# Rotary partner halves of the keys: carried by four transfers inside SBUF for each head pair instead of made by a second product

## The chip, the cores and the metric

The kernel runs on one core of a Trainium2 chip. The metric is the device time in microseconds of one launch. The engines are named as the profile names them: PE (TensorE, with its weight loads as PEld), DVE (VectorE), ACT (ScalarE), POOL (GpSimd) and SP (SyncE, which here only issues DMAs).

## The reference

A decoder of two layers is computed for 8 sequences of 256 tokens with 128 features, and a context of 512 tokens each. The part that the change touches is the first layer's cross-attention. Keys are made from the normalized context and rotated; 16 heads of 64 features attend from the tokens to the context.

```
def apply_rope(x, cos, sin):
    d2 = x.shape[-1] // 2
    x1, x2 = (x[..., :d2], x[..., d2:])
    return jnp.concatenate([x1 * cos - x2 * sin, x2 * cos + x1 * sin], axis=-1)
...
q = (lat @ Wq).reshape(b, n, HEADS, DHEAD).transpose(0, 2, 1, 3)
kv = ctx @ Wkv
...
k = apply_rope(k, cos[None, None], sin[None, None])
attn = jnp.einsum('bhnd,bhsd->bhns', q, k) * scale
attn = jnp.clip(attn, -11.0, 11.0)
attn = jax.nn.softmax(attn, axis=-1)
out = jnp.einsum('bhns,bhsd->bhnd', attn, v)
```

Before it stands a self-attention with a local window, behind it a ternary feed-forward layer, a recurrence over 256 steps, a linear attention and an 8-bit feed-forward layer.

## The kernel before, in words

The five engines each have a program of their own, written out by hand, and meet on semaphores; there is no planner. The cross-attention runs over 8 batches of 8 head pairs (p0 to p7 here). A pair holds two heads: 128 partitions are 2 heads x 64 features, and the 512 context tokens lie along the free dimension. Beside the cross-attention of batch b, the self-attention of batch b + 1 runs in 48 slots, six for each pair; the last batch has no such work beside it.

Keys are made two pairs ahead. In pair p, TensorE makes "keys a", the product of the key weights and the context (`prep_keys`, through `split_mm`, L1429 to L1431, three matmuls of 128 x 512), and later "keys b", the same product with weights whose 32-column halves are swapped (`wkx_s`), so that each row's rotary partner lies on the row's own partition. VectorE multiplies them from the PSUM bank, `k_cos` by the cosines (L1092) and `k_sin` by the signed sines (L1094), and GpSimd adds both into `kr` (`rotate`, L640), one of two buffers. `k_cos` and `k_sin` have one buffer each: VectorE waits for the rotation of the key before (`kr_ready`) ahead of `k_cos`.

The order in a pair, on TensorE: `unit(0)` (scores of half of the context, L1650), keys a, slot 0, `values_of` the pair before (L1622) and `sum_of` (L1630), slot 1, `unit(1)`, queries, slot 2, keys b, slot 3, values 0 and slot 4, values 1 (in odd pairs), slot 5. In the last pair of a batch queries and keys b stand at the end. In the first pair of a batch the output product of the batch before (L1605) stands at the end, and needs `on` of all eight pairs.

On VectorE: k_cos, `clamp(0)` (L1158), slots 0 and 1, `attended` (reciprocal `o_rec`, L1130, and `on`, L1131), `clamp(1)`, slot 2, k_sin, slots 3 to 5. On ScalarE: two exponentials of 128 x 1024 (L851), the copies of queries and values, and the slots, among them the copies `pt` of turned probabilities (L742) and the exponentials of the self-attention (L791). On GpSimd: one addition of clamped probabilities after `clamp(0)` (L662), two after `clamp(1)` (L664, L666), then the rotation of the key two pairs ahead. Slots 36 to 38 (p6) add normalization steps on VectorE (L981) and GpSimd.

The products of queries, keys and values alternate between PSUM banks (`number_jobs`, `SECOND_BANK`), and each waits until the last user of its bank has read it (`p_free`). The weights are split in two parts each before the first product (`split_weights`, on ScalarE and VectorE).

SP loads x and the context of the next batch as soon as their buffers come free (`load_next`), and at the end of the attention the eight square weights of the tail.

## Time and profile before

| | us |
|---|---|
| median of 3 runs | 1149.36 |
| lowest and highest | 1147.28 and 1156.16 |
| the profiled execution | 1147.91 |
| its span on the core | 1146.1 |
| of it busy: PE, DVE, ACT, POOL | 966.1 (84%), 682.3 (60%), 500.3 (44%), 494.0 (43%) |

The attention takes the span from about 88 to 842 us, the recurrence and linear attention from 900 to 1080. A row of a timeline gives the start in us, the duration in us, engine, line, operation, output and input, and in brackets how long the engine stood idle before it and what it waited for. "x8" means that eight instructions were merged into one row.

### The profile page before, as it was taken

The numbers are of one execution on the slowest core, as the hardware profiler recorded it, in microseconds if no ns is written. First come the engines' busy times: TensorE is split into PE (matmuls) and PEld (weight loads), VectorE is DVE, ScalarE is ACT, GpSimd is POOL, SyncE is SP. The second block draws the span as 40 slices with busy tenths as digits, with TensorE's granted clock in tenths as the row PEclk, the third lists the DMA queues.
The fourth block names the chain that finished last, engine by engine and source line by source line (L and its number), as shares of the span: only waits on it lengthen the run. The fifth ranks groups of instructions, "written<-read, shape, count | busy, mean of one in ns | idle before, by whom it ended". The sixth has DMA issues, their size and how long they took to land.

```text
span 1146.1 us, 21485 instructions
## 1 busy us (share of the span) xinstructions
PE 966.1 (84%) x8233; PEld 665.1 (58%) x8233; DVE 682.3 (60%) x1923; ACT 500.3 (44%) x1412; POOL 494.0 (43%) x615
## 2 busy tenths in 40 slices
PE   3658999998999999899899999988844899999811
PEld 2435666666665666666666575655533677677501
DVE  3356676657657766875776777575555123433478
ACT  3636654563564565466456455633310222332200
POOL 1035366356446545644644654566531012222351
PEclk8689999999899999999999999999975877877755
DMA  6000000000000000000000000000000011111400
GB/s 175 20 1 6 11 1 5 11 1 5 2 10 1 5 11 1 6 11 1 1 5 11 2 1 1 2 1 20 1 1 0 4 16 18 20 23 18 54 7 37
DMA packets 60396, 15.06 MB, mean 13 GB/s; under 512 B 41334, under 2 KB 59526, under 8 KB 60166
## 3 DMA queue, kind: packets, MB, share of 16 engines
q1 hardware_dynamic: 60294, 13.69, 6.0%
q8 instruction: 66, 1.08, 0.4%
q14 instruction: 36, 0.29, 0.1%
HBM read 10.51 MB, written 3.17 MB: 12 GB/s over the span
## 4 chain that ended last, share of the span: by engine, by line
PE 61%; DVE 20%; ACT 6%; POOL 5%; issue 3%; SPq 3%; DMA 2%; POOLq 0%; DVEq 0%
PE score_banks L1650 8%; PE out_bank L1622 7%; PE bank_a L1410 5%; PE score_banks L1429 5%; PE score_banks L1810 5%; DVE o_rec L1130 5%; DVE prob L1158 3%; PE score_banks L1454 3%; PE bank_d L1505 3%; PE score_banks L1431 3%; PE out_bank L1605 3%; PE score_banks L1430 3%; PE bank_d L1823 3%; PE out_bank L1630 2%; PE score_banks L1749 2%
## 5 line engine op out<-in xcount | busy, mean ns | idle before, releaser
L851 ACT ACTIVATE prob<-score_banks 128x1024 f32<-128x1024 f32 x128 | 131.0, 1023 | 166.0 <-PE score_banks L1650 165.8
L1650 PE MATMUL score_banks<-qh,kr 64*128 64x256 f32 x1024 | 149.6, 412 | 3.1 <-ACT qh L819 2.7
L664 POOL TENSOR_TENSOR psum<-psum,prob 128x512 f32<-128x512 f32 x64 | 81.6, 1276 | 156.7 <-DVE prob L1158 156.7
L1130 DVE RECIPROCAL o_rec<-out_bank 128x256 f32<-128x256 f32 x64 | 111.9, 1748 | 30.6 <-PE out_bank L1630 30.6
L662 POOL TENSOR_TENSOR psum<-prob 128x512 f32<-128x512 f32 x64 | 83.0, 1297 | 102.6 <-DVE prob L1158 102.6
L1622 PE MATMUL out_bank<-prob,v 128*64 128x256 f32 x1024 | 124.7, 386 | 1.3 <-DVE on L1131 1.3
L1650 PEld LDWEIGHTS score_banks<-qh,kr 64*128 64x128 f32 x1024 | 91.2, 191 | 41.8 <-issue 32.4
L791 ACT ACTIVATE prob<-prob,neg_max 128x128 f32<-128x128 f32 (+1 forms) x256 | 107.1, 426 | 12.9 <-DVE neg_max L1030 12.9
L1158 DVE TENSOR_SCALAR prob<-prob 128x1024 f32<-128x1024 f32 x128 | 101.2, 791 | 18.4 <-ACT prob L851 18.4
L902 ACT ACTIVATE prob<-score_banks 128x8 f32<-128x8 f32 x255 | 45.2, 177 | 121.5 <-PE score_banks L1810 121.5
L1622 PEld LDWEIGHTS out_bank<-prob,v 128*64 128x64 f32 x1024 | 67.8, 136 | 46.6 <-issue 17.2
L1810 PE MATMUL score_banks<-prob,pt 128*64 128x8 f32 x1020 | 89.7, 228 | 1.8 <-ACT prob L899 0.3
L1810 PEld LDWEIGHTS score_banks<-prob,pt 128*64 128x64 f32 x1020 | 68.1, 163 | 38.8 <-ACT prob L902 27.1
L1092 DVE TENSOR_TENSOR k_cos<-score_banks,cos_t 128x512 f32<-128x512 f32 x56 | 38.2, 682 | 82.1 <-PE score_banks L1431 45.9
L640 POOL TENSOR_TENSOR kr<-k_cos,k_sin 128x512 f32<-128x512 f32 x64 | 82.8, 1294 | 8.8 <-DVE k_sin L1094 8.7
L666 POOL TENSOR_TENSOR psum<-psum,prob 128x512 f32<-128x512 f32 x64 | 81.5, 1273 | 3.9
L1505 PE MATMUL bank_d<-km,q 64*128 64x128 f32 (+1 forms) x512 | 57.4, 346 | 24.4 <-DVE row_max L1025 21.0
L742 ACT ACTIVATE pt<-bank_a 128x512 f32<-128x512 f32 x96 | 57.3, 597 | 42.9 <-PE bank_a L1410 41.8
L690 POOL TENSOR_TENSOR var_eps<-mv,epsilons 128x1 f32<-128x1 f32 x48 | 9.1, 189 | 149.8 <-DVE mv L1276 149.8
L1410 PE MATMUL bank_a<-ident,prob 128*128 128x128 f32 x384 | 62.3, 286 | 11.6 <-ACT pt L742 5.4
L1410 PEld LDWEIGHTS bank_a<-ident,prob 128*128 128x128 f32 x384 | 43.1, 142 | 33.5 <-ACT pt L742 17.6
L1505 PEld LDWEIGHTS bank_d<-km,q 64*128 64x128 f32 x512 | 37.3, 203 | 40.8 <-issue 39.0
(340 smaller groups left out, 2114.3 us busy)
## 6 DMA issues: line engine op xcount, KB each, us to landing
cb<-in_ctx_dram SPq DMA_DIRECT2D x8, 256.0 KB, 2.8
bias_mask<-bias_scratch SPq DMA_DIRECT2D x1, 1536.0 KB, 7.4
xb<-in_x_dram SPq DMA_DIRECT2D x8, 128.0 KB, 2.1
prob<-in_L_xattn_Wkv_dram SPq DMA_DIRECT2D x1, 1024.0 KB, 7.1
x_scratch<-v SPq DMA_DIRECT2D x16, 64.0 KB, 1.5
att_scratch<-on SPq DMA_DIRECT2D x16, 64.0 KB, 1.5
prob<-att_scratch SPq DMA_DIRECT2D x16, 64.0 KB, 2.9
out_dram<-v SPq DMA_DIRECT2D x4, 256.0 KB, 2.5
```

The lines of the kernel that those rows point to most:

```text
L640: g.tensor_tensor(kr[:, key % 2, :], k_cos[:, :], k_sin[:, :], ALU.add).then_inc(kr_ready, 1)
L662: link(g.tensor_tensor(psum[:, p % 2, :], pp[:, 0, :], pp[:, 1, :], ALU.add))
L664: link(g.tensor_tensor(psum[:, p % 2, :], psum[:, p % 2, :], pp[:, 2, :], ALU.add))
L791: last = s.activation(pr, pr, ACT.Exp, bias=neg_max[:, qt, j, g:g + 1], accum_out=row_sum[:, qt, j, g:g + 1])
L851: s.activation(prob[:, p % 2, 2 * u:2 * u + 2, :].rearrange("p k (h q) -> p h k q", h=2), sc[:, 0:2, :].rearrange("p h (k q) -> p h k q", ...
L1130: link(w.reciprocal(o_rec[:, :], bank[:, T:2 * T]))
L1158: w.tensor_scalar(pr, pr, float(np.exp(-CLIP)), float(np.exp(CLIP)), ALU.max, ALU.min).then_inc(clamped, 1)
L1410: return nc.tensor.transpose(out_ap, in_ap, ident[0:in_ap.shape[0], 0:in_ap.shape[0]])
L1505: last = mm(bank[:, lo:lo + k.stop - k.start], q0[rows_of, q], km[rows_of, jj, k], start=True, stop=True, skip_group_check=True)
L1622: mm(o[DH * h:DH * (h + 1), 0:T], v[:, (q // 2) % 2, kb, lo:lo + DH], prob[:, q % 2, kb, T * h:T * (h + 1)], start=(kb == 0), stop=(kb == ...
L1650: last = mm(sc[:, h, k * T:(k + 1) * T], kr[rows_of, p % 2, kb * P:(kb + 1) * P], qh[rows_of, p % 2, :], start=True, stop=True, skip_group ...
L1810: last = mm(cf[lo:lo + HALF_ROWS, t * B:(t + 1) * B], a_t[:, lo:lo + HALF_ROWS], hid[:, (t - 1) * B:t * B], start=False, stop=True, skip_g ...
```

## The change

Keys b is gone with its weights `wkx_s`, and each pair has one key product. VectorE multiplies the same bank twice, by the cosines into `k_cos` and by the sines into a new tile `k_raw`, whose signs are swapped to fit the source half. SP then issues four transfers of 32 partitions x 2 KB from `k_raw` to `k_sin`, which put each half on its partner's partitions. GpSimd's rotation waits for the four. The sin multiply stands directly behind `clamp(0)`, and the bank comes free only after it. The loads of x and the context are issued between the swaps.

```
-            for b in range(1, B):
-                load_next(b - 1, b)
+            def swap_halves(key):
+                sp.wait_ge(p_free["dve"], KEYS_DONE[key])
+                if key >= 1:
+                    sp.wait_ge(kr_ready, key)
+                for lo in range(0, P, HALF):
+                    other = lo + HALF if lo % DH == 0 else lo - HALF
+                    sp.dma_start(k_sin[lo:lo + HALF, :], k_raw[other:other + HALF, :]).then_inc(k_swapped, 16)
+            load_x(0, 1)
+            load_ctx(0, 1)
+            swap_halves(0)
+            swap_halves(1)
+            for b in range(B):
+                for p in range(PAIRS):
+                    if p == 1 and b + 2 < B:
+                        load_x(b + 1, b + 2)
+                    if p == 4 and b + 2 < B:
+                        load_ctx(b + 1, b + 2)
+                    if p + 2 < PAIRS or b + 1 < B:
+                        swap_halves(n(b, PAIRS, p) + 2)
...
             def rotate(key):
-                pool.wait_ge(p_free["dve"], KEYS_DONE[key])
+                pool.wait_ge(k_swapped, SWAPS * (key + 1))
                 g.tensor_tensor(kr[:, key % 2, :], k_cos[:, :], k_sin[:, :], ALU.add).then_inc(kr_ready, 1)
...
 (split_weights, ScalarE; VectorE likewise)
                 s.activation(wk_s[:, 0, :], wkv_nat[:, 0:INNER], ACT.Identity)
-                for t in range(2):
-                    s.activation(wkx_s[:, 0, :].rearrange(swapped, t=2, d=HALF)[:, t],
-                                 wkv_nat[:, 0:INNER].rearrange(swapped, t=2, d=HALF)[:, 1 - t], ACT.Identity)
...
             def keys(job, key, part):
-                dve.wait_ge(p_full, job.full)
                 bank = prep_bank[job.bank][:, :]
-                if part == "a":
+                if part == "cos":
+                    dve.wait_ge(p_full, job.full)
                     if key >= 1:
                         dve.wait_ge(kr_ready, key)
-                    w.tensor_tensor(k_cos[:, :], bank, cos_t[:, :], ALU.mult).then_inc(p_free["dve"], 1)
+                    w.tensor_tensor(k_cos[:, :], bank, cos_t[:, :], ALU.mult)
                 else:
-                    w.tensor_tensor(k_sin[:, :], bank, sin_t[:, :], ALU.mult).then_inc(p_free["dve"], 1)
+                    if key >= 1:
+                        dve.wait_ge(k_swapped, SWAPS * key)
+                    w.tensor_tensor(k_raw[:, :], bank, sin_t[:, :], ALU.mult).then_inc(p_free["dve"], 1)
...
 (VectorE's order in a pair)
-                    keys_job("a")
+                    keys_job("cos")
                     clamp(0)
+                    keys_job("sin")
                     slots(0, 1)
                     slots(1, 2)
                     if pair >= 1:
                         attended(pair - 1)
                     clamp(1)
                     slots(2, 3)
-                    keys_job("b")
                     slots(3, 4)
...
 (TensorE's order in a pair)
-                    prep("keys a", prep_keys, "a")
+                    prep("keys", prep_keys)
...
-                        prep("keys b", prep_keys, "b")
```

## Rows read from the trace of the kernel before

**Rows 1.** The page: the chain that ended last, by engine.
```profile
PE 61%; DVE 20%; ACT 6%; POOL 5%; issue 3%; SPq 3%; DMA 2%; POOLq 0%; DVEq 0%
```

**Rows 2.** The page's groups of instructions: busy, mean ns | idle before.
```profile
L1094 DVE TENSOR_TENSOR k_sin<-score_banks,sin_t 128x512 f32<-128x512 f32 x56 | 38.2, 682 | 6.3 <-PE score_banks L1431 6.2
```

**Rows 3.** Timeline, p2 of the batch at 403 us: around the second key product.
```profile
411.39 0.49 PE L1429 MATMUL score_banks<-cn_s,wkx_s 128*128 128x512 f32 x1
...
412.19 0.60 PE L1410 MATMUL bank_a<-ident,prob 128*128 128x128 f32 x4
...
412.82 0.60 ACT L742 ACTIVATE pt<-bank_a 128x512 f32<-128x512 f32 x1
```

**Rows 4.** Timeline, p3 of the same batch.
```profile
425.31 0.42 PEld L1410 LDWEIGHTS bank_a<-ident,prob 128*128 128x128 f32 x4 [0.49 <-ACT pt L742]
...
426.57 0.38 PE L1429 MATMUL score_banks<-wv_s,cn_s 128*128 128x256 f32 x1 [0.24 <-DVE k_sin L1094]
```

**Rows 5.** The chain in order of time, p4: start, us, what.
```profile
436.84 1.00 ACT prob L851
...
441.44 0.63 PE score_banks L1454 x8
```

**Rows 6.** Timeline, p5 of the same batch.
```profile
450.02 0.61 ACT L742 ACTIVATE pt<-bank_a 128x512 f32<-128x512 f32 x1
450.26 0.50 PE L1429 MATMUL score_banks<-cn_s,wkx_s 128*128 128x512 f32 x1
...
451.16 0.63 PE L1454 MATMUL score_banks<-pt,vm 128*32 128x128 f32 x8
```

**Rows 7.** The chain in order of time, p6.
```profile
456.00 0.69 DVE k_cos L1092
...
465.95 1.27 POOL psum L666
```

**Rows 8.** Timeline, p7 and p0: VectorE, and the output product.
```profile
477.18 0.69 DVE L1092 TENSOR_TENSOR k_cos<-score_banks,cos_t 128x512 f32<-128x512 f32 x1 [1.95 <-POOL kr L640]
477.79 0.68 DVE L1158 TENSOR_SCALAR prob<-prob 128x1024 f32<-128x1024 f32 x1
...
480.17 0.42 DVE L1131 TENSOR_TENSOR on<-out_bank,o_rec 128x256 f32<-128x256 f32 x1
...
481.65 3.74 PE L1605 MATMUL out_bank<-wo,on 128*128 128x128 f32 x32
```

**Rows 9.** Timeline, p1 of the next batch.
```profile
492.52 0.69 DVE L1082 TENSOR_TENSOR cn_s<-ctx_t,cn_s 128x512 fp32r<-128x512 f32 x1 [0.38 <-ACT cn_s L809]
...
497.06 0.82 PE L1505 MATMUL bank_d<-km,q 64*128 64x128 f32 x8 [2.10 <-DVE row_max L1025]
```

**Rows 10.** Timeline, p2 and p3 of the last batch, VectorE.
```profile
787.65 1.76 DVE L1130 RECIPROCAL o_rec<-out_bank 128x256 f32<-128x256 f32 x1 [0.55 <-PE out_bank L1630]
...
794.57 0.69 DVE L1092 TENSOR_TENSOR k_cos<-score_banks,cos_t 128x512 f32<-128x512 f32 x1 [3.50 <-POOL kr L640]
...
795.77 1.75 DVE L1130 RECIPROCAL o_rec<-out_bank 128x256 f32<-128x256 f32 x1
```

**Rows 11.** DMA issues by tile, KB each, us to landing; one issue on SP's queue.
```profile
att_scratch<-on SPq DMA_DIRECT2D x16, 64.0 KB, 1.5
prob<-att_scratch SPq DMA_DIRECT2D x16, 64.0 KB, 2.9
...
774.83 0.43 SPq L509 DMA_DIRECT2D km<-in_L_attn_Ws_dram  x1
```

**Rows 12.** The start: the chain, then the timeline of the first pair.
```profile
34.85 1.04 ACT wkx_s L828 x2
...
90.50 0.69 DVE L1092 TENSOR_TENSOR k_cos<-score_banks,cos_t 128x512 f32<-128x512 f32 x1 [1.47 <-POOL kr L640]
...
93.83 0.69 DVE L1158 TENSOR_SCALAR prob<-prob 128x1024 f32<-128x1024 f32 x1 [2.04 <-ACT prob L851]
```

**Rows 13.** Windows: busy us (instructions) by engine, granted clock, DMA share, GB/s.
```profile
176.00:180.00 4.00, 4.00 (x24) 3.58 (x20) 3.96 (x8) 1.81 (x3) 1.39 (x1) 0.60 0.00 0
```

More of the change, by code:

```diff
@@ L89, in prep_targets @@
     if p == PAIRS - 1:
-        return {} if last else {"keys a": 1, "values 0": 0, "values 1": 0, "queries": 0, "keys b": 1}
+        return {} if last else {"keys": 1, "values 0": 0, "values 1": 0, "queries": 0}
     if p + 2 < PAIRS or not last:
-        target["keys a"] = (p + 2) % PAIRS
+        target["keys"] = (p + 2) % PAIRS
     target["queries"] = p + 1
-    if p + 2 < PAIRS or not last:
-        target["keys b"] = (p + 2) % PAIRS
     if p % 2 == 1:
@@ L101 @@
 Job = namedtuple("Job", "full bank before done target")
-FIRST_JOBS = {("keys a", 0): 0, ("keys b", 0): 0, ("queries", 0): 0, ("values 0", 0): 0, ("values 1", 0): 0,
-              ("keys a", 1): 1, ("keys b", 1): 1}
+FIRST_JOBS = {("keys", 0): 0, ("queries", 0): 0, ("values 0", 0): 0, ("values 1", 0): 0, ("keys", 1): 1}
+SWAPS = 4 * 16
 SECOND_BANK = ("o0", "o0", "o0", None, "d2", "d2", "o0", "o0")
@@ L119, in add @@
             queries_done.append(done[engine])
-        if kind == "keys b":
+        if kind == "keys":
             keys_done.append(done[engine])
@@ L268, in decoder @@
         k_cos = sb("k_cos", [P, S])
+        k_raw = sb("k_raw", [P, S])
         k_sin = sb("k_sin", [P, S])
@@ L399, in decoder @@
         lat_ready = sem("lat_ready")
+        k_swapped = sem("k_swapped")
         kr_ready = sem("kr_ready")
@@ L1085, in keys @@
             def keys(job, key, part):
-                dve.wait_ge(p_full, job.full)
                 bank = prep_bank[job.bank][:, :]
-                if part == "a":
+                if part == "cos":
+                    dve.wait_ge(p_full, job.full)
                     if key >= 1:
                         dve.wait_ge(kr_ready, key)
-                    w.tensor_tensor(k_cos[:, :], bank, cos_t[:, :], ALU.mult).then_inc(p_free["dve"], 1)
+                    w.tensor_tensor(k_cos[:, :], bank, cos_t[:, :], ALU.mult)
                 else:
-                    w.tensor_tensor(k_sin[:, :], bank, sin_t[:, :], ALU.mult).then_inc(p_free["dve"], 1)
+                    if key >= 1:
+                        dve.wait_ge(k_swapped, SWAPS * key)
+                    w.tensor_tensor(k_raw[:, :], bank, sin_t[:, :], ALU.mult).then_inc(p_free["dve"], 1)
             def split_weights():
                 dve.wait_ge(weights_high, 1)
-                swapped = "c (h t d) -> c t h d"
                 w.tensor_tensor(wk_s[:, 1, :], wkv_nat[:, 0:INNER], wk_s[:, 0, :].bitcast(F32), ALU.subtract)
-                for t in range(2):
-                    view = [wkx_s[:, k, :].rearrange(swapped, t=2, d=HALF)[:, t] for k in range(2)]
-                    w.tensor_tensor(view[1], wkv_nat[:, 0:INNER].rearrange(swapped, t=2, d=HALF)[:, 1 - t],
-                                    view[0].bitcast(F32), ALU.subtract)
                 w.tensor_tensor(wq_s[:, 1, :], wq_nat, wq_s[:, 0, :].bitcast(F32), ALU.subtract)
@@ L1117, in _ @@
             for key in range(2):
-                for part in "ab":
-                    keys(JOB[f"keys {part}", key], key, part)
+                for part in ("cos", "sin"):
+                    keys(JOB["keys", key], key, part)
             def attended(pair):
@@ L1165, in keys_job @@
                     def keys_job(part):
-                        if (b, p, f"keys {part}") in JOB:
-                            keys(JOB[b, p, f"keys {part}"], pair + 2, part)
-                    keys_job("a")
+                        if (b, p, "keys") in JOB:
+                            keys(JOB[b, p, "keys"], pair + 2, part)
+                    keys_job("cos")
                     clamp(0)
+                    keys_job("sin")
                     slots(0, 1)
@@ L1561, in prep_of, with prep_keys @@
                 return prep_bank[job.bank]
-            def prep_keys(job, b, part):
+            def prep_keys(job, b):
                 bank = prep_of(job)
                 c = slice(job.target * P, (job.target + 1) * P)
-                weights = wk_s if part == "a" else wkx_s
-                split_mm(bank[:, :], weights[:, 0, c], weights[:, 1, c], cn_s[:, b % 2, 0, :],
+                split_mm(bank[:, :], wk_s[:, 0, c], wk_s[:, 1, c], cn_s[:, b % 2, 0, :],
                          cn_s[:, b % 2, 1, :]).then_inc(p_full, 1)
@@ L1593, in _ @@
                 if kind[:4] == "keys":
-                    prep_keys(job, 0, kind[-1])
+                    prep_keys(job, 0)
                 if kind == "queries":
@@ L1661, in prep @@
                         job = JOB[b, p, kind]
-                        of_next = p == PAIRS - 1 or kind[:4] == "keys" and p == PAIRS - 2
-                        if of_next and kind == "keys a":
+                        of_next = p == PAIRS - 1 or kind == "keys" and p == PAIRS - 2
+                        if of_next and kind == "keys":
                             pe.wait_ge(cn_split, b + 2)
```

8 lines of the change are left out of this document (3 added, 5 removed).

## The prediction

> **What bounds the kernel now.** I read the page's shares first. TensorE is busy 84% of the span, and the chain that ended last lies on it for 61% [rows 1], so a change that takes 64 products (8 batches of 8 head pairs, three matmuls each) off TensorE looks like a gain. But the other 39% of the chain is VectorE, ScalarE and GpSimd, and what a product is worth depends on which of these ends last where it stands. So I went through one steady batch pair by pair in the timeline and the chain (403 to 498 us; p0 to p7 are its eight head pairs, one after the other), and asked of each second product whether anything waits for the time it takes.
>
> The price of one second product is seen in p2: its first matmul starts at 411.39 and the next work at 412.19, 0.80 us [rows 3]. 64 x 0.80 = 51 us is what the change would bring if TensorE ended last everywhere. A k_sin multiply takes 0.68 us and the next VectorE instruction starts some 0.61 after it [rows 2, 8].
>
> **What is removed, place by place.**
> - p2: behind the second product TensorE makes the turn at 412.19, and the ScalarE copy of it starts at 412.82 [rows 3], directly behind the exponentials that ScalarE has queued. An earlier turn waits in front of a busy ScalarE: I count 0 (bounds 0 and 0.8).
> - p3: the turn after the second product starts at 425.31, and its weight load had waited 0.49 us for the ScalarE copy that frees the bank [rows 4]. The product filled time that the copy would otherwise show as idle. What does go is the wait of the values product for k_sin, 0.24 [rows 4]: -0.24.
> - p4: the chain is on ScalarE from 436.84 until TensorE takes over at 441.44 [rows 5]; the second product (438.1) lies in that stretch: 0.
> - p5: the product starts at 450.26, the next matmul at 451.16. Without it that matmul needs the copy that ends at 450.02 + 0.61 = 450.63 [rows 6]: -0.45 after semaphore time.
> - p6: the chain is on VectorE and GpSimd, from k_cos at 456.00 through a normalization on VectorE to the last row-sum addition at 465.95 [rows 7]; nothing comes back from TensorE.
> - p7 and p0: here GpSimd's rotation releases k_cos (1.95 us of waiting in p0), k_cos stands before clamp, reciprocal and `on`, and the output product of the last batch needs `on`. `on` ends at 480.17 + 0.42 = 480.6, the output product starts at 481.65 [rows 8]. So TensorE has been about 1.0 us later than VectorE, and once its two second products are gone VectorE ends last.
> - p1: TensorE waits 2.10 us for VectorE's scores at 497.06 [rows 9]; the second product just before it is hidden whole.
>
> **What is moved.** The sin multiply now stands right behind clamp(0), before the slots, the reciprocal and clamp(1). VectorE does the same amount of work, but what stood in front of k_sin before stands behind it now, 0.61 us later wherever VectorE has no idle time there. In p2 to p5 the reciprocal or k_cos has such idle time, or nothing on the chain follows: 0. In p1 VectorE idled 0.38 before the split of cn_s [rows 9]: 0.61 - 0.38 = +0.23, against 0.2 saved because the values product no longer waits for k_sin: 0. In p6, p7 and p0 it is on the chain each time: 3 x 0.61 = +1.83. `on` is then at 480.6 + 1.83 = 482.4, against the old start of the output product, 481.65: +0.8. The product of p0 and the earlier start of p7 vanish in that wait.
>
> Sum of a batch: -0.24 - 0.45 + 0.8 = +0.1; seven batches: **+0.7**. Before the last batch's output product there was no slack on VectorE (no slots run beside it): **+1.0** more.
>
> The last batch has no self-attention beside it. Its round is k_cos, clamp, reciprocal, on, clamp, two additions, rotation, and k_cos again: k_cos waits for the rotation 3.50 us at 794.57, and there are 8.2 us from reciprocal to reciprocal [rows 10]. That round becomes 8.8. After p3 the next reciprocal had come only 10.3 us later, because the values products waited for a k_sin at the end of the round; that wait goes, and so does the same one after p5, where no key is made beside. Reciprocal to reciprocal, p2 to p6: before 8.2 + 10.3 + 8.2 + 7.8 = 34.5; now 3 x 8.8 = 26.4 and 6.1 for the round without a key = 32.5, and 0.35 lost before p2: **-1.7**.
>
> **What is added.** Four transfers of 64 KB for each pair, behind a wait on SP. The trace has no transfer inside SBUF. The nearest rows are 64 KB from SBUF to memory, 1.5 us to landing, and 64 KB back in small pieces, 2.9; issues of 64 KB follow each other by 0.43 on SP [rows 11]. A swap is 3 x 0.43 + 1.5 = 2.8 to 3 x 0.43 + 2.9 = 4.2; I take 3.4, nearer to the lower end because the pieces here are whole 2 KB rows. The rotation needs it late: GpSimd first makes three additions, the last two after clamp(1). The shortest way from the end of the moved k_sin to the rotation is in the last batch: of the 8.8 us of its round, rotation, k_cos, clamp and k_sin take 1.3 + 3 x 0.6 = 3.1, so 5.7 are left (about 6 in p7), some 2.3 more than the swap takes: 0. On SP, the loads of x and ctx of the batch after next stand between swaps; what they wait for is done a pair earlier, and the data are needed a half batch later: 0. The eight weight loads for the tail now stand behind the last swap, near 816 instead of 774, and TensorE needs them after 842: 0.
>
> At the start the cover is missing. Keys 0 and 1 are made with nothing beside them, and k_cos of key 1 waits for rotation 0, so two swaps stand in series: 6.8 us, less about 2.0 that went on the second products and on waiting for them (an estimate, of 0.8 for each product and the wait of k_sin for the second). k_cos of key 2 moves from 90.50 to about 95.3; clamp(1), which idled 2.04 before 93.83 [rows 12], takes that up: +2.8. Gone are two ScalarE copies of weights, 1.04 us on the chain [rows 12]: together **+1.8** (bounds +0.5 and +3.5, by the swap's bounds).
>
> **TensorE's clock.** In the seven batches there are fourteen waits of TensorE of 2.1 to 2.6 us (p1 and p7 of each). Behind seven of them the granted clock falls, as at 176 to 180 us, where its mean is 0.60, which is most of the time at 1.2 GHz instead of 2.4 [rows 13]. Such a stretch costs 4 x 0.4 = 1.6 us of product, one lasts twice as long. The change makes these waits longer: 2.1 + 0.8 + 0.2 = 3.1 in p1, 2.5 + 0.6 = 3.1 in p7, and a new one of some 2.3 in p0, since TensorE reaches the output product at 480.1 and `on` is there at 482.4. I take 11 slow stretches in place of 7: 4 x 1.7 = **+7**; the bounds are none more and 14 more (0 and +24).
> The Trainium skill, "TensorE: Matmul & The Clock Gate", Part 1, says that the slow clock is the default and that activity releases it; by that rule taking matmuls away beside waits costs clock, which speaks against this change, and the trace agrees in that every fall of the seven stands behind a wait.
>
> **Sum.** Against the profiled execution, 1147.9 us (span 1146.1 and 1.8 around it): +0.7 + 1.0 - 1.7 + 1.8 + 7 = +8.8, 1156.7. The median of the runs shown, 1149.4, is 1.5 above the profiled one, and the runs lie 9 us apart; I give **1157**.
>
> **The rivals.**
> - TensorE ends last after all. For it speaks that the chain passes through a second product in p2, p5, p7 and p0. Each would give 0.8: 4 x 0.8 x 7 = 22, with 1.0 at the start about 1125; against it the waits of ScalarE and of k_cos on the rotation in those same pairs. Half of it, where I misread one wait, is 1137.
> - The clock falls behind nearly every wait: 20 stretches instead of 7, 1147.9 + 1.8 + 13 x 1.7 = 1172, slower by 2%. It decides from where waits of 3 us, at p1 and p7, are always followed by a fall. For it speaks that at 2.1 to 2.6 already half are; against it the last batch, where waits under 1.4 leave the clock at full.
> - The swap comes too late for the rotation. If the four transfers don't overlap, it takes 4 x 2.1 = 8.4 us, 2.4 over the room: 7 times in p7, 6 times in the last batch and 10 us at the start give 1147.9 + 17 + 13 + 10 = 1188. It decides from a swap of 6 us. Against it stands that loads issued 0.43 apart land beside each other.
> The Trainium skill, "DMA: Bandwidth & Descriptors", advises against splitting a transfer by partitions, since the halves use the same 16 engines and serialize; that is the mechanism of this rival, and no row here shows transfers inside SBUF.
>
> **How the numbers follow.** My sum 0.52, with a range of its own of 1149 to 1163; TensorE as the bound 0.16; the clock everywhere 0.24; the late swap 0.08. The range 1137 to 1173 leaves out the far half of the first rival and the late swap. One per cent, 11.5 us, is about what a measurement of this kernel can tell from no change: faster than 1137.9 is 0.14, slower than 1160.9 takes the second and third rival and the upper edge of my sum, 0.38, and 0.48 remains.
>
> **What would show it.** Right: TensorE's busy time falls by some 50 us and its idle time rises as much; the output product waits for `on`, about 2 us, once a batch; k_cos waits for the rotation in p7 and p0 as before; the rotation waits for no DMA except at the start; batches without a slow stretch last 95 us as now. Wrong: a clean batch of 92 us (TensorE was the bound), GpSimd's rotation waiting for k_sin's transfers in the steady batches, or a changed number of slow stretches other than 9 to 13.

## The result and the profile after

The changed kernel takes **1166.7 us** (median of four runs, 1158.7 to 1168.1) where the kernel before takes 1148.3 beside it: a ratio of 1.0122, 95% interval 1.0077 to 1.0168. A second set of runs of the same kernel, below, gives 1166.3 and 1.0169 (1.0136 to 1.0203). So it is slower by some 18 us. The range of the prediction holds that; its number, 1157, is 9.7 too low, and the class that both medians fall in, slower by over 1%, had 0.38 (the first interval reaches down to 0.8%).

The profiled execution takes 1168.1 us (span 1166.3), 20.2 more than before. Not all of this is the change's. From the last reciprocal of the attention on, the two kernels do the same work; that tail lasts 311.3 us before, 318.0 after, and 314.7 in a second profile of the changed kernel, and in the profiles of the other kernels below it lies anywhere from 306.6 to 318.9. What the change can have done is in the attention: its last reciprocal starts at 834.8 before and at 848.3 after (850.9 in the second profile), 13.5 to 16.1 later. The medians say 18.

The page of the changed kernel: busy time of the engines (its first entry answers to the 966.1 us of the table of before), the chain by engine [rows 1], GpSimd's rotation with what it waited for, and the new transfers.
```profile
PE 942.5 (81%) x8041; PEld 648.9 (56%) x8041; DVE 685.3 (59%) x1921; ACT 498.8 (43%) x1410; POOL 493.2 (42%) x615
...
PE 46%; DVE 27%; POOL 11%; ACT 7%; issue 4%; SPq 3%; DMA 2%; POOLq 0%; DVEq 0%
...
L659 POOL TENSOR_TENSOR kr<-k_cos,k_sin 128x512 f32<-128x512 f32 x64 | 82.6, 1291 | 14.8 <-DMA k_sin<-k_raw 14.8
...
k_sin<-k_raw SPq DMA_DIRECT2D x256, 64.0 KB, 2.0
```
TensorE did shed its work, but its busy time fell by 23.6 us only, where the prediction had some 50: part of the rest ran at a lower clock. In the two kernels below that run the batches at full clock it is 989.0 and 940.3, 48.7 apart. 15 points of the chain left TensorE, 13 of them for VectorE and GpSimd, and the end came later. Of 64 rotations only the two at the start waited for a transfer; GpSimd's idle time before them was 14.8 us in all.

The timeline of the changed kernel across p7 and p0 of one batch (the stretch of [rows 8]):
```profile
475.38 0.69 DVE L1107 TENSOR_TENSOR k_cos<-score_banks,cos_t 128x512 f32<-128x512 f32 x1 [1.23 <-POOL kr L659]
475.99 0.68 DVE L1170 TENSOR_SCALAR prob<-prob 128x1024 f32<-128x1024 f32 x1
476.59 0.68 DVE L1111 TENSOR_TENSOR k_raw<-score_banks,sin_t 128x512 f32<-128x512 f32 x1
476.76 1.28 POOL L681 TENSOR_TENSOR psum<-prob 128x512 f32<-128x512 f32 x1 [1.47 <-DVE prob L1170]
477.19 1.12 DVE L1093 TENSOR_TENSOR lat_s<-x_t,lat_s 128x256 fp32r<-128x256 f32 x1
478.24 1.75 DVE L1142 RECIPROCAL o_rec<-out_bank 128x256 f32<-128x256 f32 x1
...
485.14 0.69 DVE L1107 TENSOR_TENSOR k_cos<-score_banks,cos_t 128x512 f32<-128x512 f32 x1 [2.54 <-POOL kr L659]
...
486.35 0.68 DVE L1111 TENSOR_TENSOR k_raw<-score_banks,sin_t 128x512 f32<-128x512 f32 x1
486.95 1.75 DVE L1142 RECIPROCAL o_rec<-out_bank 128x256 f32<-128x256 f32 x1
488.73 0.42 DVE L1143 TENSOR_TENSOR on<-out_bank,o_rec 128x256 f32<-128x256 f32 x1
...
489.21 1.05 PE L1616 MATMUL out_bank<-wo,on 128*128 128x128 f32 x7 [0.42 <-DVE on L1143]
```
`k_raw` stands directly in front of the reciprocal now, and the output product starts the moment `on` is there, where before it came 1.0 us behind it [rows 8]. One row I hadn't reckoned with: the subtraction `lat_s` takes 1.12 us. In the kernel before, the timeline has it at the same place as
```profile
469.92 0.42 DVE L1078 TENSOR_TENSOR lat_s<-x_t,lat_s 128x256 fp32r<-128x256 f32 x1
470.09 1.39 POOL L662 TENSOR_TENSOR psum<-prob 128x512 f32<-128x512 f32 x1 [1.47 <-DVE prob L1158]
```
Before, it started 0.17 ahead of GpSimd's addition; now the multiply stands in front of it and it starts 0.43 behind.

TensorE's two long waits of a batch [rows 9], in the changed kernel, and the granted clock in the windows behind them (columns as in [rows 13]):
```profile
473.93 0.65 PE L1641 MATMUL out_bank<-psum,ones 128*64 128x256 f32 x4 [3.15 <-POOL psum L685]
...
504.86 0.82 PE L1517 MATMUL bank_d<-km,q 64*128 64x128 f32 x8 [2.58 <-DVE row_max L1040]
```
```profile
476.00:480.00 4.00, 4.00 (x23) 3.78 (x22) 3.98 (x5) 1.63 (x3) 1.28 (x1) 0.62 0.20 48
...
508.00:512.00 4.00, 4.00 (x27) 2.23 (x25) 1.88 (x4) 2.86 (x10) 0.51 (x1) 0.78 0.00 0
```
They are 2.9 to 3.2 us in p7 and 2.6 in p1 (2.8 in the first batch), and behind 13 of the 14 the clock falls; before it was 7 of 14.

The start (see [rows 12]): first key, its four transfers, rotation 0; then k_cos of the third key, clamp(1), and TensorE's wait.
```profile
82.19 0.68 DVE L1111 TENSOR_TENSOR k_raw<-score_banks,sin_t 128x512 f32<-128x512 f32 x1
...
86.92 1.26 POOL L659 TENSOR_TENSOR kr<-k_cos,k_sin 128x512 f32<-128x512 f32 x1 [9.54 <-DMA k_sin<-k_raw]
...
94.86 0.69 DVE L1107 TENSOR_TENSOR k_cos<-score_banks,cos_t 128x512 f32<-128x512 f32 x1 [5.29 <-POOL kr L659]
...
96.67 1.39 DVE L1170 TENSOR_SCALAR prob<-prob 128x1024 f32<-128x1024 f32 x1
...
100.90 1.44 PE L1517 MATMUL bank_d<-km,q 64*128 64x128 f32 x8 [3.13 <-DVE vm L1028]
```
From the end of k_raw (82.87) to the rotation are 4.05 us, and k_cos of the third key is 4.4 later than before. In the steady batches the four issues take less; the DMA queue's row of one swap there is
```profile
120.70 2.41 SPq L509 DMA_DIRECT2D k_sin<-k_raw  x4
```
so the last is issued 1.8 us after the first and lands at 3.8 (the median of all 64 swaps; the longest took 5.7).

### The profile page after: what moved, and what is told of

Read it like the earlier page. It is cut to its first block, busy times and chain, and to the rows that moved or that the text cites. A ratio compares the mean times of both kernels' runs of the same rounds, so it can differ in the third digit from the quotient of the medians.

```text
span 1166.3 us, 21402 instructions
## 1 busy us (share of the span) xinstructions
PE 942.5 (81%) x8041; PEld 648.9 (56%) x8041; DVE 685.3 (59%) x1921; ACT 498.8 (43%) x1410; POOL 493.2 (42%) x615
## 4 chain that ended last, share of the span: by engine, by line
PE 46%; DVE 27%; POOL 11%; ACT 7%; issue 4%; SPq 3%; DMA 2%; POOLq 0%; DVEq 0%
DVE o_rec L1142 6%; PE score_banks L1661 6%; PE out_bank L1633 5%; DVE prob L1170 5%; PE score_banks L1819 5%; PE bank_a L1422 4%; PE bank_d L1832 3%; POOL kr L659 3%; PE score_banks L1466 3%; PE bank_d L1517 3%; POOL psum L685 2%; POOL psum L683 2%; PE score_banks L1441 2%; DVE stats L982 2%; PE score_banks L1758 2%
## 5 line engine op out<-in xcount | busy, mean ns | idle before, releaser
L1661 PE MATMUL score_banks<-qh,kr 64*128 64x256 f32 x1024 | 156.1, 426 | 15.4 <-ACT qh L838 9.0
L1661 PEld LDWEIGHTS score_banks<-qh,kr 64*128 64x128 f32 x1024 | 95.3, 198 | 52.5 <-issue 40.4
L1170 DVE TENSOR_SCALAR prob<-prob 128x1024 f32<-128x1024 f32 x128 | 105.4, 824 | 9.2 <-ACT prob L866 9.2
L1633 PEld LDWEIGHTS out_bank<-prob,v 128*64 128x64 f32 x1024 | 68.0, 138 | 48.7 <-issue 18.6
L1819 PE MATMUL score_banks<-prob,pt 128*64 128x8 f32 x1020 | 93.6, 232 | 1.5 <-ACT prob L914 0.3
L1819 PEld LDWEIGHTS score_banks<-prob,pt 128*64 128x64 f32 x1020 | 72.0, 169 | 37.5 <-ACT prob L917 26.2
L1107 DVE TENSOR_TENSOR k_cos<-score_banks,cos_t 128x512 f32<-128x512 f32 x48 | 33.1, 690 | 96.3 <-POOL kr L659 48.6
L659 POOL TENSOR_TENSOR kr<-k_cos,k_sin 128x512 f32<-128x512 f32 x64 | 82.6, 1291 | 14.8 <-DMA k_sin<-k_raw 14.8
L1517 PE MATMUL bank_d<-km,q 64*128 64x128 f32 (+1 forms) x512 | 59.8, 357 | 34.7 <-DVE row_max L1040 29.4
```

Of the source, the lines that this page charges most:

```text
L659: g.tensor_tensor(kr[:, key % 2, :], k_cos[:, :], k_sin[:, :], ALU.add).then_inc(kr_ready, 1)
L1170: w.tensor_scalar(pr, pr, float(np.exp(-CLIP)), float(np.exp(CLIP)), ALU.max, ALU.min).then_inc(clamped, 1)
L1517: last = mm(bank[:, lo:lo + k.stop - k.start], q0[rows_of, q], km[rows_of, jj, k], start=True, stop=True, skip_group_check=True)
L1633: mm(o[DH * h:DH * (h + 1), 0:T], v[:, (q // 2) % 2, kb, lo:lo + DH], prob[:, q % 2, kb, T * h:T * (h + 1)], start=(kb == 0), stop=(kb == ...
L1661: last = mm(sc[:, h, k * T:(k + 1) * T], kr[rows_of, p % 2, kb * P:(kb + 1) * P], qh[rows_of, p % 2, :], start=True, stop=True, skip_group ...
L1819: last = mm(cf[lo:lo + HALF_ROWS, t * B:(t + 1) * B], a_t[:, lo:lo + HALF_ROWS], hid[:, (t - 1) * B:t * B], start=False, stop=True, skip_g ...
```

## The experiments

The questions were: do the transfers cost anything beside the start; is a VectorE multiply in that place what a batch pays for; what is the clock's part; and is `lat_s` the missing term. A measure that all of them share is the **period of a batch**, k_cos of p0 to k_cos of the next p0. A batch with the clock at full is called clean. A **shift** is the start of an instruction in one kernel less its start in another.

| kernel | median us (runs) | ratio to before, 95% | k_cos of first p0 | periods, batches 2 to 7 | last reciprocal |
|---|---|---|---|---|---|
| before | 1148.3 (4) | | 90.5 | 95.2 to 98.2 | 834.8 |
| changed | 1166.7 (4) | 1.0122, 1.0077 to 1.0168 | 94.9 | 97.4 to 98.9 | 848.3 |
| changed, again | 1166.3 (6) | 1.0169, 1.0136 to 1.0203 | 94.6 | 97.4 to 99.2 | 850.9 |
| no transfers | 1158.6 (6) | 1.0092, 1.0061 to 1.0123 | 89.3 | 97.4 to 99.1 | 844.7 |
| one more multiply | 1181.2 (6) | 1.0281, 1.0244 to 1.0319 | 96.9 | 99.7 to 101.8 | 870.5 |
| changed, filled | 1148.7 (12) | 0.9999, 0.9977 to 1.0022 | 95.9 | 95.9 to 96.1 | 835.7 |
| before, filled | 1141.3 (9) | 0.9926, 0.9897 to 0.9955 | 90.9 | 95.2 to 95.4 | 825.2 |
| filled, multiply at its old place, no transfers | 1245.7 (6) | 1.0839, 1.0800 to 1.0878 | 87.7 | 108.4 to 111.6 | 932.4 |
| filled, multiply later still | 1144.6 (12) | 0.9957, 0.9929 to 0.9985 | 93.9 | 95.1 to 95.4 | 827.0 |
| before, filled, small second product | 1132.9 (5) | 0.9888, 0.9866 to 0.9909 | 91.2 | 94.3 to 94.4 | 824.5 |
| multiply later still, filled, two buffers | 1129.9 (6) | 0.9829, 0.9791 to 0.9868 | 90.9 | 94.1 to 94.4 | 812.7 |
| before, filled, two buffers | 1136.6 (6) | 0.9888, 0.9835 to 0.9942 | 91.3 | 95.2 to 95.3 | 821.8 |
| changed order, filled, two buffers | 1126.3 (6) | 0.9814, 0.9786 to 0.9842 | 91.1 | 93.7 to 93.9 | 811.1 |

Each ratio is against runs of the kernel before on the same chip.

**Without the transfers.**
```
-                    sp.dma_start(k_sin[lo:lo + HALF, :], k_raw[other:other + HALF, :]).then_inc(k_swapped, 16)
...
-                pool.wait_ge(k_swapped, SWAPS * (key + 1))
-                g.tensor_tensor(kr[:, key % 2, :], k_cos[:, :], k_sin[:, :], ALU.add)
+                pool.wait_ge(p_free["dve"], KEYS_DONE[key])
+                g.tensor_tensor(kr[:, key % 2, :], k_cos[:, :], k_raw[:, :], ALU.add)
...
-                    if key >= 1:
-                        dve.wait_ge(k_swapped, SWAPS * key)
```
(SP's waits of `swap_halves` go too; the ends of two lines are left out.)

> The changed kernel without its four transfers: the rotation waits for the sine multiply itself and adds the unswapped halves, so the keys come out wrongly rotated. Theory A (three causes: sine multiply in VectorE's path, transfers only at the start, slower clock behind longer waits): in the steady batches the rotation never waited for a transfer, so a batch stays at 97 to 99 us from k_cos to k_cos; only the start gets back about 5 us (k_cos of the third key at about 90 instead of 94.9); about 1161 us, 1.010 to 1.013 of the kernel before. Rival B (the transfers or SP's queue cost in every pair): the whole 18 us come back, 1148 or less.

The start is 5.6 us earlier, the periods are what they were with the transfers, and the median is 8 lower, 2 below my theory's number; at the last reciprocal of the profile it is 3.6. So the transfers cost at the start and nowhere else; the steady batches are long without them too.

**One more multiply on VectorE**, of the same size, right behind the first.
```
                     w.tensor_tensor(k_raw[:, :], bank, sin_t[:, :], ALU.mult).then_inc(p_free["dve"], 1)
+                    w.tensor_tensor(k_dup[:, :], bank, sin_t[:, :], ALU.mult)
```


> The changed kernel with the sine multiply made twice at its new place (once into a spare tile). Theory A: 0.61 us more in p6, p7 and p0 of seven batches, 3 x 7 x 0.61 = 12.8, and 5 x 0.6 = 3 in the last batch: 16 us slower than the changed kernel, about 1182 us. If the place is hidden and only the clock or the transfers cost, it is within 4 us of the changed kernel, 1163 to 1171.

1181.2, 14.5 over the changed kernel. Followed through the batch at 485 us, the additional 0.61 moves the reciprocal of p6 by 0.60, adds nothing at that of p7, 0.60 at that of p0, 0.61 at that of p1 and 0.5 by p2, 2.25 in all. So a VectorE step in this place is paid for in p6 and p0, as the sum had it. It is paid for in p1 and p2 too, 1.1 together, where I had nothing, and not in p7, where I had 0.61: that the total came near my 16 us is in part two misses against each other. The last section has the reason for p7.

**Filling TensorE's two waits**, in the changed kernel and in the kernel before. Five small matmuls into a bank that is free at that time, which nobody reads, stand in front of the wait in p1 and in p7.
```
+            def fill(b, job, count):
+                pe.wait_ge(a_free, n(b + 1, ACT_JOBS, SETUP_A + job + 1))
+                for _ in range(count):
+                    mm(bank_a[0:HALF_ROWS, 0:KEEP], ident[:, 0:HALF_ROWS], w_qkv_t[:, 0:KEEP], start=True, stop=True,
+                       skip_group_check=True)
...
+                        if p == PAIRS - 1 and not last:
+                            fill(b, A_REC, 5)
...
+                        if p == 1 and not last:
+                            fill(b, A_CN, 5)
```


> The changed kernel with five small matmuls (128 rows, 64 x 192 results into the idle bank_a, nothing reads them) ahead of TensorE's long waits in p1 and p7 of the seven batches. Theory A with its clock part: the stretches at 1.2 GHz behind these waits go, 13 of them at 1.6 us and more: 15 to 20 us faster than the changed kernel, about 1149 us, and a batch lasts 95 to 96 us. Rival C (the clock is only a companion, the longer path on VectorE decides): the granted clock stays at 1.00 in those stretches and the time doesn't move by more than 4 us.

> The kernel before with the same five small matmuls at the same two places. Theory A: its seven slow stretches go, 8 to 12 us faster than the kernel before, about 1137 us, a batch at 95.1 us each. Rival C: no change, 1146 to 1150. Against the changed kernel with the same filling it shows what the change costs with the clock out of the question: theory A says 9 to 12 us (start 5, last output product 1, batches 5).

Both come out faster than they were without, by 17.9 us (changed; I had expected 15 to 20) and 7.0 (before; I had expected 8 to 12), by doing more. One window of 100 us of each, first of the changed kernel, then of the changed kernel filled, then of the kernel before filled (clock in the third column from the end):
```profile
300.00:400.00 100.00, 89.16 (x680) 60.08 (x678) 67.76 (x177) 54.55 (x139) 51.68 (x54) 0.95 0.11 26
```
```profile
300.00:400.00 100.00, 90.99 (x714) 62.27 (x713) 70.99 (x185) 55.81 (x140) 52.21 (x54) 1.00 0.12 29
```
```profile
300.00:400.00 100.00, 97.29 (x747) 66.34 (x745) 69.13 (x185) 57.59 (x151) 54.21 (x55) 1.00 0.02 5
```
With the waits filled no stretch between 108 and 768 us is below full clock in either. (Two falls remain in the changed kernel, at 103 and at 768 us, and none in the kernel before, so what follows holds strictly for the batches between.) That leaves the change nearly without the clock: 7.5 us by the medians, 10.5 at the last reciprocal, of which 5.0 are there at the first k_cos of p0, 4.5 come over the seven batches (six of them 0.73 longer each), and 1.0 in the last. My expectation for this difference had been 9 to 12. And it gives the clock's part of the change: 18.4 - 7.5 = 11 us by the medians, 13.5 - 10.5 = 3 and 16.1 - 10.5 = 5.6 by the two profiles of the changed kernel.

In the clean pair of kernels the shift can be followed from pair to pair (start of the exponentials, or of the reciprocal where a VectorE step is asked for; clean changed less clean before, zero at p6 of the batch): reciprocal in p6 +0.60, in p7 +1.89, in p0 +2.47; exponentials of p1 +1.57, p2 +1.51, p3 +1.52, p4 +1.21, p5 +1.21, p6 +0.72. Every step of the sum is in it at its size but one: p7 adds 1.29, not 0.61. The other 0.7 are `lat_s`.

**The multiply later still**: behind slots 0 and 1, so that `lat_s` runs first.
```
                     clamp(0)
-                    keys_job("sin")
                     slots(0, 1)
                     slots(1, 2)
+                    keys_job("sin")
```


> As the run with filling on the changed kernel (1148.7 us, clean batches 95.95), transfers included, but the sine multiply stands still later in its pair: behind slots 0 and 1, in front of the reciprocal's wait, so that in p7 the subtraction lat_s runs before GpSimd's second addition begins, as in the kernel before. Theory (lat_s, 0.42 us before and 1.12 after, is slow because it runs beside GpSimd's addition, and this is the +0.7 that my sum lacked): lat_s takes 0.42 to 0.5 us, a clean batch 95.2, with p6 perhaps 0.6 better still as VectorE's slots go to GpSimd earlier: 94.6; median 1140 to 1144. Rival (the longer lat_s doesn't reach the end of the batch, or has another cause): lat_s stays near 1.1, or a clean batch stays at 95.9 with lat_s at 0.42; median 1148.

```profile
465.82 0.42 DVE L1093 TENSOR_TENSOR lat_s<-x_t,lat_s 128x256 fp32r<-128x256 f32 x1
465.98 1.40 POOL L681 TENSOR_TENSOR psum<-prob 128x512 f32<-128x512 f32 x1 [1.47 <-DVE prob L1170]
```
`lat_s` (timeline of this kernel) is ahead of the addition by 0.16 again and takes 0.42. Shifts over this batch against the run with the old order: reciprocal of p7 -1.18 (0.7 of `lat_s`, 0.49 that had come back in p6), and -0.71 at the end; in the other batches -1.3 and -0.86. The period is 95.1, that of the kernel before, and the median 4.1 lower. `lat_s` was the missing term; the rest of what this order gains is p6's.

**The multiply at its old place**, behind clamp(1), filled and without transfers. (The edits of the first experiment, and `keys_job("sin")` moved behind clamp(1).)

> The filling matmuls of the run on the changed kernel, no transfers (the rotation adds k_cos and k_raw, so the keys are not rotated), and the sine multiply behind clamp(1) as in the kernel before: this leaves the removed product and nothing else of the change in the steady batches. Theory (the product was worth next to nothing, the later multiply is what costs): the batches, 95.95 us in the run with filling on the changed kernel and 95.2 on the kernel before, come to 94.5 to 95.2, since -0.24 and -0.45 in p3 and p5 stay and the three 0.61 go; the subtraction lat_s in p7 takes 0.42 us again; median 1137 to 1142. Rival A (the second product itself was on the path in more places than I found): batches of 93 or less. Rival B (the later multiply costs nothing, the additional 0.75 us of a batch come from elsewhere in the removal): batches stay at 95.9.

All three were far off: 109 us a batch. The list of waits of this kernel (us in total, times, longest) has a line that is nowhere else of this size (waits of TensorE for this multiply are at most 7.2 us in the kernels with the multiply further forward, 5.0 in the kernel before):
```profile
PE score_banks L1435 <- DVE k_raw L1105: 75.8, 31, 3.7
```
In the kernel before, the cosine multiply frees one bank for the next product and the sine multiply another, later. With one product both multiplies read the same bank, and it comes free with the later one; in p3, where no second bank is used, the queries' product stands right behind. So with one product the multiply can't stay at its old place. The experiment didn't answer what it was made for; the next one does.

**The second product made small**, in the kernel before, filled.
```
+                if part == "b" and job.full > 7:
+                    mm(bank[:, 0:P], weights[:, 0, c], cn_s[:, b % 2, 0, 0:P], start=True, stop=True).then_inc(p_full, 1)
+                    return
                 split_mm(bank[:, :], weights[:, 0, c], weights[:, 1, c], cn_s[:, b % 2, 0, :],
```


> The kernel before with filling (1141.3 us, clean batches 95.2) in which each second product of the batches is one matmul of 128 columns instead of three of 512, so that k_sin holds wrong data; the banks, the waits and the place of the sine multiply stay. This takes away TensorE's time for the product, about 0.7 of 0.8 us, and nothing else. Theory (my placing of the product): p3 -0.24 and p5 -0.45 are waits of which part or all goes, and in p7 and p0 the output product comes earlier until `on` sets it, at most 1.0: a batch of 93.5 to 94.2, median 1130 to 1135. Rival A (the product is on the path in more pairs): 92.5 or less, below 1124. Rival B (it is worth nothing at all, since ScalarE and GpSimd set the pace): 95.0 or more, 1140 or more.

94.3 instead of 95.2, just above my theory's 94.2, with the median in its range: eight products of 0.8 us are worth 0.9 a batch. The shifts put 0.48 of it in p5 (0.45 in the sum) and 0.42 in p0 and p1. In the timeline of this kernel
```profile
470.96 0.43 DVE L1131 TENSOR_TENSOR on<-out_bank,o_rec 128x256 f32<-128x256 f32 x1
...
471.44 3.73 PE L1608 MATMUL out_bank<-wo,on 128*128 128x128 f32 x31
```
the output product starts with `on`, 1.0 us earlier as forecast, but the exponentials of p1 come only 0.30 earlier, as does GpSimd's rotation in p0: there GpSimd is the next in line. (The last reciprocal of this profile is only 0.7 earlier than that of the filled kernel before, where the periods bring some 5: in the last batch the clock falls twice, at 755 and 785 us.)

**Two buffers each of k_cos, k_raw and k_sin**, with the waits filled and the multiply behind slot 1, and buffers and filling in the kernel before.
```
-                    if key >= 1:
-                        dve.wait_ge(kr_ready, key)
-                    w.tensor_tensor(k_cos[:, :], bank, cos_t[:, :], ALU.mult)
+                    if key >= 2:
+                        dve.wait_ge(kr_ready, key - 1)
+                    w.tensor_tensor(k_cos[:, key % 2, :], bank, cos_t[:, :], ALU.mult)
```


> As the run before it here (filling, sine multiply behind slots 0 and 1), with two buffers each of k_cos, k_raw and k_sin, and a semaphore of the transfers for each: k_cos then waits for the rotation before last. Theory (GpSimd's rotation releases k_cos in p7, p0, in the last batch and at the start, and the two swaps at the start stand in series because of it): k_cos no longer waits for GpSimd's last rotation in p7 and p0, VectorE gains up to 2.5 us there of which GpSimd's own three additions and the rotation give back most, so 0.5 to 1.5 a batch; third key's k_cos at the start 2 to 3 us earlier; last batch 1 to 2 us; together 1130 to 1138. Rival (GpSimd itself is the bound in these pairs, and k_cos only shows it): batches unchanged, the start 2 us, 1139 to 1143.

> The same two things, filling matmuls and two buffers each of k_cos and k_sin, on the kernel before (both products, no transfers, 1141.3 us with filling alone): the fair partner of the run with two buffers on the changed kernel. Theory: the buffers are worth the same 0.5 to 1.5 us a batch and 1 to 2 in the last one, but at the start less than 1 since no swap stands in series there: 1130 to 1137, level with or below the changed kernel with the same help. Rival (once VectorE and GpSimd are relieved TensorE is the next bound and the removed product starts to pay): the changed kernel with two buffers is 5 us or more faster than this one.

Here the change pays. With this help it is at 1129.9 and the kernel before at 1136.6; the two intervals overlap a little, but the periods, 94.1 against 95.2, are clear. (The pair differs in the multiply's place too.) The buffers bring 1.0 a batch in the changed kernel and nothing in the kernel before, where k_cos comes 1.5 earlier in p0 and the exponentials of p1 don't move: the output product starts there without any wait for `on`, so TensorE, with its second products in p7 and p0, is last. That these products are the reason is argued; a run with two buffers and the small product would show it. The rival I had noted for this pair was right, and my theory that the two would be level was not. But `lat_s` in this kernel:
```profile
460.09 1.29 POOL L682 TENSOR_TENSOR psum<-prob 128x512 f32<-128x512 f32 x1 [0.63 <-DVE prob L1171]
460.21 1.45 DVE L1094 TENSOR_TENSOR lat_s<-x_t,lat_s 128x256 fp32r<-128x256 f32 x1 [0.20 <-ACT lat_s L823]
```

**The changed kernel's order with two buffers**: `keys_job("sin")` back behind clamp(0).

> As the run with two buffers on the changed kernel (1129.9 us, batches 94.1), with the sine multiply back directly behind clamp(0), the changed kernel's own place. In that run lat_s took 1.45 us, beside GpSimd's first addition which had started 0.12 us earlier, and k_raw came behind it. With k_raw first, lat_s starts 0.6 us later, in the second half of that addition. Theory (VectorE is slowed only while it runs beside GpSimd): lat_s takes 0.9 to 1.1 us, the reciprocal of p7 starts no later, 0 to 0.3 earlier; in p6 the 0.6 us come back; batches 94.1 to 94.7, median 1130 to 1134. Rival (order between lat_s and k_raw doesn't matter once the buffers are there): 94.1 and 1130.

`lat_s` takes 1.12, the period is 93.8, the median 1126.3. That is below both my theory and the rival: the 0.6 us in p6 come back, p7 gains nothing, but p1 gives another 0.35 that I had not seen. The ratio, 0.9814, is the lowest of all versions, though its interval overlaps that of the run with two buffers and the later multiply.

**The changed kernel again.**

> The changed kernel once more, unaltered, with as many runs as the others have: its median stood 18 us above the kernel before, but its profiled execution had 6.7 us of this in the tail, which the change doesn't touch. Theory (that tail is chance): median 1161 to 1164, ratio 1.011 to 1.014, attention as in the first profile (last reciprocal near 848), tail 309 to 313. Rival (something of the change reaches the tail, for instance the weight loads that now stand behind the last swap): the tail is 317 or more again, median 1165 to 1168.

The median, 1166.3, is the first one's, so the 18 us are real and my expectation was 2 to 5 too low. The tail is 314.7, between theory and rival; it settles nothing by itself. Over all profiles the tail averages 313.4 in the nine profiles of kernels with the change and 312.7 in the four without it, so nothing of the change shows in it.

## Why the prediction came out as it did

The mechanism was right: the second products lay on the path nearly nowhere, VectorE and GpSimd took over, the start and the clock paid. Two terms were too small, the start and the batches, and a third, the clock, came out near its number for other reasons than mine. The measured time lies in the range also because the range was 36 us wide.

| term | forecast | measured |
|---|---|---|
| start | +1.8 | +5.0 at k_cos of the first p0, +4.0 at the exponentials of p2 (filled pair) |
| seven batches | +0.7 | +4.5 (filled pair) |
| last batch | +1.0 - 1.7 | +1.0 (filled pair), +0.4 (unfilled) |
| clock | +7 (0 to 24) | +11 (medians), +3 and +5.6 (profiles) |
| sum | +8.8 | +18 (medians) |

- **p2, p3, p4, p5** held: 0, -0.31 (forecast -0.24), 0, -0.49 (-0.45), and 0 in p1.
- **"In p6, p7 and p0 it is on the chain each time: 3 x 0.61"** held for the multiply itself (+0.60 in p6 and in p0). It was the step that failed all the same: it moves what stands behind the multiply by 0.61 and takes for granted that each of these instructions lasts as long as before. In p7 `lat_s` moves from ahead of GpSimd's addition to behind its start, and goes from 0.42 to 1.12 us. These 0.7 a batch are nearly all of the difference between the forecast of +0.1 and the +0.73 measured. (The second clamp of p4 is stretched as well, from 0.91 to 1.41, and there nothing waits for it.)
- **The slack of 1.0 at the output product** held: +2.47 at the reciprocal of p0 is +1.57 at p1, and the run with the small product shows the same 1.0 from the other side. The new wait there, where I had said 2.3, is 1.57 in the filled kernel and 0.4 to 2.2 in the first profile; in the second it is 0 in four of seven, all four in p0 behind a fall of twice the usual length.
- **The swap** was sized at 3.4 us (2.8 to 4.2): 3.8 in most of the steady batches and at most 5.7, 4.05 and 3.9 at the start up to the rotation. No rotation in the steady batches waits for it, so the late swap is out. The Trainium skill, "DMA: Bandwidth & Descriptors", section "Rules for kernel authors", says that transfers to disjoint partition halves serialize. Here each of the four lands 2.0 us after its own issue, 0.6 after the one before it, so the whole 2.0 do not follow one another; whether the four take turns for the shorter time of moving their bytes, issues 0.6 apart can't show.
- **The start** was mis-sized. For the third k_cos, 4.8 less 1.04 is 3.8 and it was 4.4: two swaps of 4.0 instead of 3.4, less 1.7 at the first k_cos in place of the copies' 1.04. Then I let clamp(1) end the matter at +1.8; it was at +2.8, and from there to the exponentials of p2 another 3.1 came in the first profile, with TensorE's 3.13 us behind `vm` and the clock at 0.52 in the next window. In the filled pair it was +3.5 and another 0.6. Without transfers k_cos of the third key is 1.2 earlier than before; two buffers, which let the swaps overlap, take most of the loss away (k_cos of p0 at 90.9).
- **The last batch's ring** held in part: 8.7 us a round (8.8) and 6.6 for the round without a key (6.1), but the round behind p3, 10.4 before, is 9.8 in both profiles (8.7 in the filled one), where I had said 8.8; so the two profiles save 0.7 there and not 2.0. And its output product waits longer: where it waited 3.07 us (second profile, filled, no transfers) it took 5.5 to 6.5 us instead of the 3.8 that it takes behind 2.15 and 2.91. The length of the wait alone doesn't decide this: in the kernel with the small product it waited 1.8 and took 5.5.
- **The clock**: 13 falls behind the fourteen waits in place of 7, where I had said 11, and 13 again in the second profile; each profile has a fourteenth fall elsewhere (at the start, in the last batch). Against the sign that I had set, 9 to 13, thirteen is the upper edge and fourteen one over. Their price was not one number. Against the filled run, in the batch at 475 us of the first profile, the fall behind p7's wait delays the exponentials of p0 by 1.57 us, and k_cos, reciprocal and rotation of p0 by 0.00, for GpSimd's path is the longer one there. Four falls of twice the length behind p7's wait, in the second profile, leave 0.6 to 0.8. Outside the first batch a fall behind p1's wait reaches the end of the batch, at 1.5, and one of twice the length at 2.4 to 3.0. In the kernel before falls in either place reach it, at 1.3 to 1.6, and the one of twice the length at 2.75. So twice the falls cost little more: periods 2 to 7 grow by 2.2 on average (changed) and by 1.9 (before). The profiles show 3 to 6 us for the clock; the medians show 11, and where the rest comes from stays open. That the forecast of +7 lies between the two is luck: it took each further fall at one price.
- **TensorE as the bound** is out: a clean batch was 95.9, and the small product brought 0.9, not 3.2.
- **Slips in the sums**, none of which decides anything: by its own steps the upper bound of the start is +3.3, not +3.5; the late swap's six rounds of the last batch at 2.4 each are 14, not 13; and 1157 leaves out most of the 1.5 us by which the median stood above the profiled execution.

## What to carry to other kernels

When an instruction is moved in front of others, look not only at what they wait for but at what the other engine is doing at their new time: a VectorE operation with two inputs in SBUF that slips behind the start of one of GpSimd's pays for the rest of it, here 0.7 us of its 1.28, and so does a clamp. Freeing the engine that isn't last gives little until the next in line is freed too; here the same change is 18 us slower alone and, with two buffers and the waits filled, 0.6 to 0.7% faster than the kernel before with the same help. And where TensorE's waits are followed by falls of the clock, as these of 2.1 to 3.2 us, a few matmuls that nobody reads can be cheaper than the clock: here 7 and 18 us.

## What the runs showed of the hardware

**`lat_s` ends 0.28 us after GpSimd's addition, whenever it starts behind that addition's start.** It is a subtraction of two tensors in SBUF; in one kernel its seven steady instances last the same to 0.03.

| kernel | starts, against the start of GpSimd's addition | lasts | ends after that addition's end |
|---|---|---|---|
| before; multiply later still | 0.16 ahead | 0.42 | |
| two buffers, multiply later still or kernel before | 0.12 behind | 1.45 | 0.28 |
| changed; changed and filled; changed order with two buffers | 0.44 behind | 1.12 | 0.28 |
| one more multiply | 1.03 behind | 0.53 | 0.28 |

By these rows the two don't share, they take turns: who comes second waits for the first to end. That is why the additional multiply cost nothing in p7: it only shortened what was left to wait for. In the first line it is GpSimd's addition that takes 1.39 instead of 1.28, and 1.57 in the one batch of the kernel before where both start at once; there too it ends 1.14 after `lat_s`. The row of the last line, timeline of that kernel:
```profile
488.20 1.28 POOL L682 TENSOR_TENSOR psum<-prob 128x512 f32<-128x512 f32 x1 [1.48 <-DVE prob L1172]
489.23 0.53 DVE L1094 TENSOR_TENSOR lat_s<-x_t,lat_s 128x256 fp32r<-128x256 f32 x1
```
The Trainium skill, "VectorE: DVE Perf Modes", section "Two Vector instructions with no wait between them", names a second SBUF read interface that VectorE uses for the second of two SBUF inputs and that it shares with GpSimd; the rows agree with such an interface, taken by one of the two for the length of an instruction. A multiply with one input in PSUM, `k_raw`, takes its 0.68 beside the same addition.

**A clamp does the same, at 0.55.** It has one input, in SBUF, and its output there. All 22 clamps of 128 x 1024 that start behind the start of an instruction of GpSimd in the kernel before end 0.55 to 0.56 after it and take 0.76 to 1.58 us; the other 106 take 0.68 to 0.70. A pair, timeline of the kernel before, p6:
```profile
456.31 1.28 POOL L622 TENSOR_TENSOR k<-k,l_g 128x512 f32<-128x512 f32 x1
456.61 1.53 DVE L1158 TENSOR_SCALAR prob<-prob 128x1024 f32<-128x1024 f32 x1
```
So the trace of the kernel before already had the sign that an instruction can get longer by its place.

**The clock and short waits.** In p7 and p1 of the batches, waits of 2.1 to 2.6 us were followed by a fall from 2.4 GHz to 1.2 in 7 of 14 cases (the kernel before), waits of 2.6 to 3.2 in 13 of 14 in each profile of the changed kernel and in 12 of 14 without the transfers. With five small matmuls in each wait there was no fall behind it in either kernel; the two falls that the filled changed kernel still has stand at other waits, of 3.12 and 3.07 us. Length alone doesn't decide: in the last batch of the kernel with the small product the clock fell at a wait of 1.8 us.
